# Three node passes and a final copy of a four-layer graph network joined into one pipeline

## The diff under test

The three node passes and the copy become one phase, `finish_layer_3`, over 13 bunches of up to four tiles (49 tiles, no padding). First it multiplies `e_w2` and `e_b2` with the lower half of `n_w1` once, so that the sums in `acc` go straight into the inner layer. In each step of the unrolled loop TensorE turns bunch n, multiplies bunch n-1, turns the inner values of bunch n-2 and multiplies those of bunch n-3. Biases are added on VectorE, the rectifier stands on ScalarE, and the result is stored into the output. `agg`, `u` and `x4` no longer exist in device memory.

```diff
@@ -2801,10 +2801,10 @@
                         (3, square_last), (1, copy_hid(0)), (2, relu_hid(1)), (3, root_last), (2, copy_hid(1)), (3, relu_last), slots=S, count=TILE_COUNT)
 
 
-def layer_3(kit, ins, x3, h3, x4, own):
+def layer_3(kit, ins, x3, h3, out, own):
 
     nc, v = kit.nc, kit.nc.vector
-    hw, agg, u = (kit.dram(n, (NTG * P, D)) for n in ("l3_hw", "l3_agg", "l3_u"))
+    hw = kit.dram("l3_hw", (NTG * P, D))
 
     def tables(dve, s, g, t, banks):
         s.mark(v.tensor_copy(t["out"][:, :, :], by_tile(banks[0])))
@@ -2815,27 +2815,174 @@
               scratch=("out",), wide={"b1": ins["L3_gnn_e_b1"]}, after=tables, steps=(0, 2))
     sum_pass(kit, "l3_sum", True, table=hw, own=own)
 
-    def take_sums(dve, s, g, t):
-        s.link(v.tensor_copy(t["sums"][:, :, :], kit.acc[:, bass.ds(g.times(G), G), 0:D]))
-        s.link(v.tensor_tensor(t["out"][:, :, :], degree(kit, g, t), each(t["b2"]), ALU.mult))
-
-    def add_bias(dve, s, g, t, banks):
-        s.link(v.tensor_tensor(t["out"][:, :, :], t["out"][:, :, :], by_tile(banks[0]), ALU.add))
-
-    node_pass(kit, "l3_agg_", {}, ["sums"], {"w2": ins["L3_gnn_e_w2"]}, [([(0, "w2")], None)], [("out", agg)],
-              scratch=("sums", "out"), wide={"b2": ins["L3_gnn_e_b2"]}, before=take_sums, after=add_bias, steps=(2, 1))
-
-    def relu(dve, s, g, t, banks):
-        s.link(v.tensor_scalar(t["out"][:, :, :], by_tile(banks[0]), 0.0, None, ALU.max))
-
-    node_pass(kit, "l3_inner", {"h": h3, "agg": agg}, ["h", "agg"], {"w1a": ins["L3_gnn_n_w1"][0:D, :], "w1b": ins["L3_gnn_n_w1"][D:2 * D, :]},
-              [([(0, "w1a"), (1, "w1b")], ins["L3_gnn_n_b1"])], [("out", u)], scratch=("out",), after=relu, steps=(0, 1))
-
-    def add(dve, s, g, t, banks):
-        s.link(v.tensor_tensor(t["x"][:, :, :], t["x"][:, :, :], by_tile(banks[0]), ALU.add))
-
-    node_pass(kit, "l3_out", {"u": u, "x": x3}, ["u"], {"w2": ins["L3_gnn_n_w2"]}, [([(0, "w2")], ins["L3_gnn_n_b2"])], [("x", x4)],
-              after=add, steps=(0, 1))
+    finish_layer_3(kit, ins, x3, h3, out)
+
+
+def finish_layer_3(kit, ins, x3, h3, out):
+
+    nc, v = kit.nc, kit.nc.vector
+    with Phase(kit, "l3_end") as ph:
+        w1a, w1b, we2, w2 = (ph.sb(n, [P, D]) for n in ("w1a", "w1b", "we2", "w2"))
+        be2 = ph.sb("be2", [P, 1])
+        b1, b2 = ph.sb("b1", [P, D]), ph.sb("b2", [P, D])
+        we2_t, w_sums, b_sums = (ph.sb(n, [P, D]) for n in ("we2_t", "w_sums", "b_sums"))
+        h = [ph.sb(f"h{u}", [P, G, D]) for u in range(4)]
+        x = [ph.sb(f"x{u}", [P, G, D]) for u in range(4)]
+        both_t = [ph.sb(f"both_t{u}", [P, 2, G, P]) for u in range(2)]
+        inner = [ph.sb(f"inner{u}", [P, G, D]) for u in range(2)]
+        inner_t = [ph.sb(f"inner_t{u}", [P, G, P]) for u in range(2)]
+        w_in, turned_w, copied_w, joined_w, kept_w = (ph.sem(n) for n in ("w_in", "turned_w", "copied_w", "joined_w", "kept_w"))
+        h_in = [ph.sem(f"h_in{u}") for u in range(4)]
+        x_in = [ph.sem(f"x_in{u}") for u in range(4)]
+        gone = [ph.sem(f"gone{u}") for u in range(4)]
+        turned, copied, made, step = (ph.sem(n) for n in ("turned", "copied", "made", "step"))
+        inner_turned, relued, last_made, added = (ph.sem(n) for n in ("inner_turned", "relued", "last_made", "added"))
+        block = ph.block()
+        N = len(BUNCH)
+
+        def bunch_of(bank, m):
+            return bank[:, 0:m * P].rearrange("p (c e) -> p c e", c=m)
+
+        @block.sync
+        def _(sp):
+            for tile, rows in ((we2, ins["L3_gnn_e_w2"]), (w1b, ins["L3_gnn_n_w1"][D:2 * D, :]), (be2, ins["L3_gnn_e_b2"].rearrange("(p o) -> p o", o=1)),
+                               (w1a, ins["L3_gnn_n_w1"][0:D, :]), (w2, ins["L3_gnn_n_w2"]), (b1, rows_of(ins["L3_gnn_n_b1"]).broadcast_to([P, D])),
+                               (b2, rows_of(ins["L3_gnn_n_b2"]).broadcast_to([P, D]))):
+                sp.dma_start(tile[:, :], rows).then_inc(w_in, 16)
+
+            def load(g):
+                t, m = BUNCH[g]
+                if g >= 4:
+                    sp.wait_ge(copied, 2 * (g - 3))
+                sp.dma_start(h[g % 4][:, 0:m, :], tiles_of_rows(h3, t, m)).then_inc(h_in[g % 4], 16)
+                if g >= 4:
+                    sp.wait_ge(gone[g % 4], 16 * (g // 4))
+                sp.dma_start(x[g % 4][:, 0:m, :], tiles_of_rows(x3, t, m)).then_inc(x_in[g % 4], 16)
+
+            def store(g):
+                t, m = BUNCH[g]
+                sp.wait_ge(added, 2 * (g + 1))
+                full = m if t + m < NT else m - 1
+                if full:
+                    sp.dma_start(tiles_of_rows(out, t, full), x[g % 4][:, 0:full, :]).then_inc(gone[g % 4], 16)
+                if full < m:
+                    sp.dma_start(out[(NT - 1) * P:NODES, :], x[g % 4][0:LAST, full, :]).then_inc(gone[g % 4], 16)
+
+            for g in range(3):
+                load(g)
+
+            def load_ahead(g):
+                if g + 3 < N:
+                    load(g + 3)
+
+            in_step(N, (1, store), (0, load_ahead))
+            for u in range(4):
+                last = 16 if u == (N - 1) % 4 and BUNCH[-1][1] > 1 else 0
+                sp.wait_ge(gone[u], 16 * len(range(u, N, 4)) + last)
+
+        @block.tensor
+        def _(pe):
+            pe.wait_ge(w_in, 7 * 16)
+            nc.tensor.transpose(kit.bank[0][:, 0:P], we2[:, :], kit.ident[:, :]).then_inc(turned_w, 1)
+            pe.wait_ge(copied_w, 1)
+            nc.tensor.matmul(kit.bank[1][:, 0:D], we2_t[:, :], w1b[:, :], start=True, stop=True).then_inc(joined_w, 1)
+            nc.tensor.matmul(kit.bank[1][:, D:2 * D], be2[:, 0:1].broadcast_to([P, P]), w1b[:, :], start=True, stop=True).then_inc(joined_w, 1)
+            pe.wait_ge(kept_w, 1)
+
+            def turn(g):
+                t, m = BUNCH[g]
+                pe.wait_ge(h_in[g % 4], 16 * (g // 4 + 1))
+                if g:
+                    pe.wait_ge(copied, 2 * g)
+                for c in range(m):
+                    nc.tensor.transpose(kit.bank[0][:, c * P:(c + 1) * P], h[g % 4][:, c, :], kit.ident[:, :])
+                    last = nc.tensor.transpose(kit.bank[1][:, c * P:(c + 1) * P], kit.acc[:, t + c, 0:D], kit.ident[:, :])
+                last.then_inc(turned, 1)
+
+            def multiply(g):
+                m = BUNCH[g][1]
+                pe.wait_ge(copied, 2 * (g + 1))
+                if g >= 2:
+                    pe.wait_ge(step, 2 * (g - 1))
+                for c in range(m):
+                    into = kit.bank[2 + g % 2][:, c * D:(c + 1) * D]
+                    nc.tensor.matmul(into, both_t[g % 2][:, 0, c, :], w1a[:, :], start=True, stop=False)
+                    last = nc.tensor.matmul(into, both_t[g % 2][:, 1, c, :], w_sums[:, :], start=False, stop=True)
+                last.then_inc(made, 1)
+
+            def turn_inner(g):
+                m = BUNCH[g][1]
+                pe.wait_ge(step, 2 * (g + 1))
+                if g >= 2:
+                    pe.wait_ge(relued, g - 1)
+                for c in range(m):
+                    last = nc.tensor.transpose(kit.bank[4 + g % 2][:, c * P:(c + 1) * P], inner[g % 2][:, c, :], kit.ident[:, :])
+                last.then_inc(inner_turned, 1)
+
+            def multiply_inner(g):
+                m = BUNCH[g][1]
+                pe.wait_ge(relued, g + 1)
+                if g >= 2:
+                    pe.wait_ge(added, 2 * (g - 1))
+                for c in range(m):
+                    last = nc.tensor.matmul(kit.bank[6 + g % 2][:, c * D:(c + 1) * D], inner_t[g % 2][:, c, :], w2[:, :], start=True, stop=True)
+                last.then_inc(last_made, 1)
+
+            in_step(N, (0, turn), (1, multiply), (2, turn_inner), (3, multiply_inner))
+
+        @block.scalar
+        def _(act):
+            act.wait_ge(turned_w, 1)
+            nc.scalar.copy(we2_t[:, :], kit.bank[0][:, 0:P]).then_inc(copied_w, 1)
+            act.wait_ge(joined_w, 2)
+            nc.scalar.copy(w_sums[:, :], kit.bank[1][:, 0:D])
+            nc.scalar.copy(b_sums[:, :], kit.bank[1][:, D:2 * D]).then_inc(kept_w, 1)
+
+            def copy(g):
+                m = BUNCH[g][1]
+                act.wait_ge(turned, g + 1)
+                if g >= 2:
+                    act.wait_ge(made, g - 1)
+                for k in range(2):
+                    nc.scalar.copy(both_t[g % 2][:, k, 0:m, :], bunch_of(kit.bank[k], m)).then_inc(copied, 1)
+
+            def relu(g):
+                m = BUNCH[g][1]
+                act.wait_ge(inner_turned, g + 1)
+                if g >= 2:
+                    act.wait_ge(last_made, g - 1)
+                nc.scalar.activation(inner_t[g % 2][:, 0:m, :], bunch_of(kit.bank[4 + g % 2], m), ACT.Relu).then_inc(relued, 1)
+
+            in_step(N, (0, copy), (2, relu))
+
+        @block.vector
+        def _(dve):
+            dve.wait_ge(w_in, 7 * 16)
+            dve.wait_ge(kept_w, 1)
+
+            def add_degree(g):
+                t, m = BUNCH[g]
```

(33 more changed lines are left out.)

## The program it belongs to

```python
h = jnp.maximum(_layernorm(x, axis=-1), 0.0)
x = x + _L3_gnn_ref(h, edge_index, ...)

def _L3_gnn_ref(h, edge_index, e_w1, e_b1, e_w2, e_b2, n_w1, n_b1, n_w2, n_b2):
    row, col = (edge_index[0], edge_index[1])
    diff = h[row] - h[col]
    e = jax.nn.relu(diff @ e_w1 + e_b1) @ e_w2 + e_b2
    agg = jax.ops.segment_sum(e, row, num_segments=h.shape[0])
    z = jnp.concatenate([h, agg], axis=1)
    return jax.nn.relu(z @ n_w1 + n_b1) @ n_w2 + n_b2
```

## The kernel as it stood

| | before |
|---|---|
| time, median of 3 runs | 12995.59 us (12990.47 to 13003.08) |
| profiled execution | 13006.17 us, span 13004.1 us |
| mean granted TensorE clock | 0.816 |
| busy: TensorE matmul / VectorE / ScalarE / GpSimd | 7924.4 / 8106.9 / 4646.5 / 7714.8 us |
| first weight load of `l3_agg_` issued at / end of the span | 12640.69 / 13004.1 us |

### Its profile

The page is one execution under the profiler, slowest core; times in us unless marked ns, Lnnn a source line. Parts: engine busy times, 40 slices in busy tenths (PEclk is TensorE's granted clock), DMA queues, the critical chain, the costliest instruction groups (busy, mean ns, idle before and its releaser), DMA issues. The chain is left out here.

```text
span 13004.1 us, 197251 instructions
## 1 busy us (share of the span) xinstructions
PE 7924.4 (61%) x55829; PEld 5834.5 (45%) x55829; DVE 8106.9 (62%) x24665; ACT 4646.5 (36%) x11986; POOL 7714.8 (59%) x7609
## 2 busy tenths in 40 slices
PE   2666632444477762477731566655666669867767
PEld 1444532444355551355520455544444434455555
DVE  9710532222499986599962899978999957522221
ACT  1343101222166660477720334334444423323320
POOL 5777456777577765777746566645666500067760
PEclk7888865555699996799965898878999989888885
DMA  5999864333777775677765988876777721122132
GB/s 170 301 309 311 248 209 131 105 104 104 187 210 212 212 174 179 187 214 214 213 149 150 231 255 256 255 187 203 200 200 200 187 61 29 36 53 52 52 47 85
DMA packets 1997775, 2236.94 MB, mean 172 GB/s; under 512 B 331915, under 2 KB 1627296, under 8 KB 1996635
## 3 DMA queue, kind: packets, MB, share of 16 engines
q1 hardware_dynamic: 1631195, 1189.67, 31.5%
q0 software_dynamic: 365504, 1034.65, 29.8%
HBM read 1529.77 MB, written 696.92 MB: 171 GB/s over the span
## 5 line engine op out<-in xcount | busy, mean ns | idle before, releaser
L1500 POOL DMA_INDIRECT l_attend_rows<-pair_table,idx_d x1856 | 1940.3, 1045 | 630.3 <-issue 559.6
L744 POOL DMA_INDIRECT l_sum_gat<-l_hw,idx_s x928 | 905.5, 976 | 1299.4 <-DVEq L927 1013.7
L876 DVE TENSOR_TENSOR acc<-acc,bank 128x129 f32 x1392 | 403.4, 290 | 1996.3 <-PE bank L863 1801.6
L1500 POOL DMA_INDIRECT l_attend_sent_gat<-latent_table,idx_s x928 | 977.2, 1053 | 735.5 <-DVE l_attend_sent_prod L1208 393.3
L1500 POOL DMA_INDIRECT l_attend_recv_gat<-latent_table,idx_d x928 | 989.6, 1066 | 607.0 <-DVE l_attend_recv_prod L1208 357.2
L1415 ACT CAST l_attend_lines<-bank 128x512 bf16<-128x512 f32 x1856 | 1031.3, 580 | 178.0 <-PE bank L1362 83.4
L744 POOL DMA_INDIRECT l_neigh_x<-y,idx_d x928 | 889.1, 958 | 305.8 <-issue 281.3
L639 POOL DMA_INDIRECT rows_by_dst<-edges_row,edges_pos_d x830 | 829.1, 999 | 266.4 <-issue 241.0
L1359 PE MATMUL bank<-ident_bf,l_attend_hot 128*128 128x512 bf16 x1856 | 719.9, 388 | 351.5 <-ACT l_attend_lines L1415 350.6
L863 PE MATMUL bank<-l_neigh_x,l_neigh_oh 128*128 128x129 f32 x1856 | 477.8, 438 | 622.9 <-issue 609.8
L1362 PE MATMUL bank<-ident_bf,l_attend_line_bf 128*128 128x128 bf16 x7424 | 724.5, 221 | 0.0
(11 more groups left out here) (496 smaller groups left out, 23565.8 us busy)
## 6 DMA issues: line engine op xcount, KB each, us to landing
l_attend_hot<-one_hots_by_dst SPq DMA_DIRECT2D x464, 256.0 KB
l_attend_recv_rows<-rows_by_dst SPq DMA_DIRECT2D x232, 512.0 KB
l_attend_sent_rows<-rows_by_src SPq DMA_DIRECT2D x232, 512.0 KB
rows_by_edge<-edges_row SPq DMA_DIRECT2D x166, 650.0 KB
l_attend_own<-own_pair SPq DMA_DIRECT2D x928, 99.0 KB
states<-l_attend_state SPq DMA_DIRECT2D x464, 136.0 KB
l_edges_x<-rows_by_dst SPq DMA_DIRECT2D x232, 264.0 KB
one_hots_by_dst<-l_neigh_hot SPq DMA_DIRECT2D x232, 256.0 KB, 2.4
```

The source lines that it names most:

```text
L744: pool.indirect_dma_start(out=self.gat[u][:, c, 0:self.width], out_offset=None, in_=self.table, in_offset=bass.IndirectOffsetOnAxis(ap=sel ...
L876: kit.nc.vector.tensor_tensor(into, into, kit.bank[g.u][:, k * width:(k + 1) * width], ALU.add).then_inc(added[g.u], 1)
L1500: pool.indirect_dma_start(out=into[g % n][:, c, :], out_offset=None, in_=table, in_offset=bass.IndirectOffsetOnAxis(ap=index[:, g * G + c: ...
```

## Timing with the edit

The kernel now needs 1.8% less time.

| | before | after |
|---|---|---|
| time, median | 12999.33 us (12990.47 to 13006.41) | 12772.33 us (12761.65 to 12774.62) |
| ratio, 95% interval | | 0.9821 (0.9809 to 0.9834) |
| span of the profiled execution | 13004.1 us | 12759.9 us |
| first weight load of the changed part, to the end of the span | 12640.69 to 13004.1: 363.4 us | 12618.66 to 12759.9: 141.2 us |

The kernel is 227 us faster by the medians. The changed part is 222 us shorter; it also starts 22 us earlier in this one execution, which lies in code that did not change. So from here on each kernel is read by its changed part alone, from its first weight load to the end of its span; times are set against the kernel before on the same chip.

The account below looks back on a forecast made before the run. It took TensorE's work plus its wait for h behind the store as the bound: opening 31, nine steps 106, end 14, so 151 us in place of 367, 216 less: 12778 us, range 12742 to 12815.

Parts of the forecast that it names:

- all that is removed lay on the path: Last 367 us of the span: everything removed lies on the path that sets the end; 216 us less.
- each step waits for h behind the store: Joined phase: SyncE's store waits for the addition of x, the next load follows, TensorE waits for h, some 4.9 us.
- The size of the wait: TensorE's gap per step: 0.70 + 0.36 + 0.4 + 3.26, with semaphores some 4.9 us.
- The addition: VectorE's addition of x after a step's last product, ahead of the store: 0.70 us of the wait.
- the 0.4 for the load's issue: SyncE's issue of the load of h after the store's issue: 0.4 us, beside 3.26 for its landing.
- The clock: TensorE's work per bunch: 9.4 us at the lower clock, about 4.9 at the higher; the gap costs the higher for part.
- the nine steps: Steps of the joined phase that wait for h: 11.8 us each (9.8 to 14.3), 106 us together.
- Opening and end: Opening (boundary, seven weight loads, joined weights, first steps) some 31 us; last steps and last store 14 us.
- The other side: No gain only if each bunch took 28 us, all in series and slower: about 13,000 us; same 0.02, slower 0.01.

## Review

### Why the prediction was right, and where its terms were off

The prediction was 12778 us with a range of 12742 to 12815; the kernel took 12772.33 us, 227 less than before. The changed part fell from 363.4 to 141.2 us, by 222; the prediction had 216.

**The main cause.** The gain is work that TensorE no longer does, and waits and round trips of whole passes. The kernel before with the weights joined once and the biases added on VectorE had a changed part of 264.2 us: 99 us of the 222. Alone, the join gave 62 us and the biases 49. The join takes a whole pass away, in which TensorE was busy for 44 of 72 us, so not all of the 99 is TensorE's work. The other 123 us left only when the passes became one: TensorE's idle time fell from 147 to 63 us and its busy time from 117 to 78, with the padding tiles gone and a mean granted clock of 0.71 in place of 0.58. With TensorE relieved, the last pass had still taken 112.9 us, because each group's addition waited for a store (about 2.2 us) and then a load into the buffer that was stored (about 3), and the copy to the output had still taken 13.0. How the 123 split between round trips, their order, boundaries and the seven padding tiles was not tried part by part. The split also depends on the side from which it is taken: the biases gave 49 us when taken off TensorE in the old passes, but put back alone into the new kernel they cost 76.

The overlap of bunches, for which the stages lie in different steps, is worth nothing here: with all stages of a bunch in one step the changed part took 143.4 us against 141.2. That kernel had no wait for h; its waits within a bunch came to 47.5 us, as much as the 47.6 us of the new kernel for h. Set against the 70.6 us of the new kernel with h loaded ahead of the stores, the overlap would be worth some 73 us; the two edits were not run together.

**That all that is removed lay on the path.** This step held for the passes as a whole: 222 us went. It was too simple for the last pass, where the path had a second limit close behind the first: with the biases moved off TensorE that pass fell only from 117.8 to 113.2 us, since VectorE waited for the next group's load, and that for a store, before it added products that had been ready for 3.6 us.

**That each step waits for h behind the store.** This was the step that carried the number, and it held. TensorE waited for h nine times, 47.6 us in all, and a step took 11.9 us (the first turns of steps lie at 12649.36 and 12744.37, eight steps apart) where 11.8 were predicted. With h loaded by GpSimd ahead of the stores the wait was gone and the changed part took 70.6 us. "DMA: Bandwidth & Descriptors" of the Trainium skill, section "Issuing engines are not separate DMA queues", says that issuing from several engines saves only the sequencer's issue time. The rate was not short either (63 GB/s in these steps, and 148 with h from GpSimd). But here more than issue time was saved: the move took away SyncE's wait for the addition, which stood ahead of the load.

**The size of the wait.** The prediction had 4.9 us from the end of TensorE's work to the landing: addition 0.70, the issues of store and load 0.36 and 0.4, load 3.26, semaphores. TensorE's idle time was 4.4 to 5.6 us, 5.3 in the mean. Two terms were off, in opposite directions. The addition was mis-sized: VectorE first adds the bias and the degree to the inner values of a younger bunch, then the bias of x, and only then the sum, so that 0.70 + 1.14 + 0.61 + 0.70 = 3.2 us of VectorE follow the products of the inner layer. In one step the addition ended 1.6 us after TensorE's last product (12693.70 and 12692.14 in the trace), in place of 0.7. Against that, the 0.4 for the load's issue was counted twice, since the load's time in the trace runs from the start of its issue (in that step both start at 12694.15), and the load was shorter, 2.97 us.

**The clock.** The prediction put a step's TensorE work between 4.9 us at the upper clock and 9.4 at the lower, and took 6.9 without working out where in between. Measured were 11.9 - 5.3 = 6.6 us. That 6.9 came so close is in part luck, since both bounds were too high: the rows that they add up include time in which the next row already runs. At the upper clock a step took 4.0 us; at the lower, products start 0.43 us apart in the new kernel and transpositions 0.21, which gives an estimate of 7.7 us for twelve of each. Each step began at the lower level (0.64 us for the two records of a product) and reached the upper one (0.39) 4 to 6 us later, and the wait took it away again; the granted clock was 0.71 over the nine steps, and 1.00 in the steady stretch when the wait was gone. This is what "TensorE: Matmul & The Clock Gate" of the Trainium skill describes under "HAM oscillation": bursts of products with a DMA wait between them start slow each time. The trace agrees.

**Opening and end.** Counted from the first weight load, the opening took 25.0 us (27.3 predicted, which is 31 without the 3.7 us ahead of that load), the nine steps 106.3 (106), the end 9.9 (14). Opening and end were both a little shorter. The nine steps are as close as they are because, within a step, a wait that was 0.4 us longer met work that was 0.3 us shorter. The 22 us by which the changed part began earlier in the profiled execution stand in no term.

**The other side.** For no gain each bunch would have needed 28 us. Nothing came near: even with the biases put back on TensorE most steps took about 20 us.

### What to carry to other kernels

When passes are joined, say for each part of the gain what it is: work off the busiest engine, or a wait off the chain. Measure each alone, in the old kernel and in the new, and look for the second limit just behind the first, since it decides what the first part is worth. In a queue that issues in order, a load must not stand behind a store that waits for the end of the current step: here that order cost as much as the overlap could give, and loads issued by an idle engine took the changed part from 141.2 to 70.6 us.

### What the runs showed of the hardware

The same work on TensorE ran at either clock. With the biases put back into the new kernel as products of one row, a step's 15.64 us of work with no gap ran at a granted 0.50 throughout, and seven of the nine steps that wait for h stayed at that level. In two the clock rose on the way, and in the opening 17.4 us of work with such products ran at 1.00. The windows of one of these two steps and of that stretch of the opening (the granted clock is the third number from the end):

```profile
12771.84:12782.10 10.26, 10.26 (x52) 8.16 (x52) 2.17 (x6) 1.67 (x3) 0.00 (x0) 0.85 0.08 24
12689.80:12707.20 17.40, 17.39 (x106) 13.70 (x106) 5.83 (x16) 3.35 (x6) 0.00 (x0) 1.00 0.00 0
```

In the new kernel, without these products, all nine steps began at the lower level and rose after 4 to 6 us. In the inner pass of the kernel before, which had them, the clock was 0.50; with its biases on VectorE it was 0.67. So the upper level was rarer with such products, but they did not rule it out, and what decided in each step the runs do not show. "TensorE: Matmul & The Clock Gate" of the Trainium skill, Part 1, says that sustained activity releases the clock. The nine steps of the new kernel agree; the 15.64 us that stayed at the lower level do not, and there the measurement decides.

Such a product was not cheap either. Four tiles with one full product each took 2.08 us at the lower clock, and 5.6 to 5.8 with a product of one row behind each (in the new kernel with the biases put back, and in the last pass before), so the small product nearly tripled the stage.
